# Chunked recurrence: the inversion's block rows in 8 transfers per part, and the inverses stored ahead of the tile's other transfers

### What is the reference?

```python
def step(carry, x):
    S_f, S_s = carry
    S_f = fdt[..., None, None] * S_f
    S_s = sdt[..., None, None] * S_s
    err_f = vt - jnp.einsum('bhk,bhkv->bhv', kt, S_f)
    err_s = vt - jnp.einsum('bhk,bhkv->bhv', kt, S_s)
    bkt = bt[..., None, None] * kt[..., :, None]
    S_f = S_f + bkt * err_f[..., None, :]
    S_s = S_s + bkt * err_s[..., None, :]
    S_fc = _cap(S_f + rf * S_s)
    S_sc = _cap(S_s + rf * S_f)
    ot = fgt[..., None] * jnp.einsum('bhk,bhkv->bhv', qt, S_fc) + sgt[..., None] * jnp.einsum('bhk,bhkv->bhv', qt, S_sc)
    return ((S_fc, S_sc), ot)
_, o = jax.lax.scan(step, (S0, S0), xs)
```

### What does the change do?

`nblk_s` gets a layout in which a part's four tiles lie side by side in each of the 128 rows, so that one transfer brings a block row of all four (1,024 pieces of 16 numbers in place of 256): 8 transfers of 64 KB per part in place of 32 of 16 KB. `nb` is ordered row, tile, column. From the third part on, the inversion starts one group earlier. `store_part` is issued before the store of a tile's output, without waiting for the state of the groups, and the wait for its landing stands between the tile's factors and its blocks.

```diff
-        nblk_s = dram("nblk_s", (T, NB // 2, 2 * SUB, H0, 2 * SUB))
+        nblk_s = dram("nblk_s", (8, P, T // 8, H0, 2 * SUB))
...
-        PART_AT = 2
+        PART_AT = (2, 2, 1, 1, 1, 1, 1, 1)
...
                 for j in range(NB):
-                    q, part_ = j // 2, slice(SUB * (j % 2), SUB * (j % 2) + SUB)
-                    for t in range(PT):
-                        sp.dma_start(nb[j:P:NB, t, :].rearrange("h (s o) -> h s o", o=SUB), nblk_s[PT * c + t, q, part_, :, part_].rearrange("s h o -> h s o")).then_inc(nb_in, 16)
+                    rows, part_ = slice(SUB * j, SUB * j + SUB), slice(SUB * (j % 2), SUB * (j % 2) + SUB)
+                    sp.dma_start(nb[j:P:NB, :].rearrange("h (n o) -> h n o", o=SUB), nblk_s[c, rows, :, :, part_].rearrange("s t h o -> h (s t) o")).then_inc(nb_in, 16)
...
+            for i in range(2, T):
+                c = i // PT
+                if i % PT == 0:
+                    store_part(c)
+                store_tile(i - 2)
+                sp.wait_ge(av_mm, 4 * i - 4)
+                sp.wait_ge(s_new, 4 * i - 4)
                 load_tokens(i)
                 load_right(i)
                 load_left(i)
+                if i % PT == 0:
+                    sp.wait_ge(inv_out, 32 * (c + 1))
                 load_blocks(i)
                 load_ends(i)
-            for i in range(2, T):
-                store_tile(i - 2)
-                sp.wait_ge(av_mm, 4 * i - 4)
-                sp.wait_ge(s_new, 4 * i - 4)
-                c = i // PT
-                if i % PT == 0:
-                    store_part(c)
-                    sp.wait_ge(inv_out, 32 * (c + 1))
-                load_tile(i)
                 if i % PT == 0 and c + 1 < T // PT:
                     load_part(c + 1)
...
-                dve.wait_ge(nb_in, 16 * NB * PT * (c + 1))
+                dve.wait_ge(nb_in, 16 * NB * (c + 1))
...
-                        q -= PART_AT
+                        q -= PART_AT[part]
```

More of the change, by code:

```diff
@@ L607, in layer_kernel @@
         inv_mem = res[:, :, :].rearrange("p t d -> p (t d)")
-        nb = inv_mem[:, 0:PT * SUB * SUB].rearrange("p (t n) -> p t n", t=PT)
+        nb = inv_mem[:, 0:PT * SUB * SUB]
         tb = inv_mem[:, PT * SUB * SUB:2 * PT * SUB * SUB].rearrange("p (t n) -> p t n", t=PT)
@@ L769, in chunk_sync @@
             load_part(1)
[L771 to L776, removed]
             def store_tile(i):
@@ L785, in chunk_sync @@
                 sp.wait_ge(s_new, 4 * i - 4)
-                c = i // PT
+                load_tokens(i)
+                load_right(i)
+                load_left(i)
                 if i % PT == 0:
-                    store_part(c)
                     sp.wait_ge(inv_out, 32 * (c + 1))
-                load_tile(i)
+                load_blocks(i)
+                load_ends(i)
                 if i % PT == 0 and c + 1 < T // PT:
@@ L824, in chunk_pool @@
                 pool.wait_ge(ss_kept, 8 * i + 8)
-                pool.dma_start(nblk_s[i].rearrange("q r h o -> (q r) (h o)"), ssa[:, n, :, :].rearrange("p h o -> p (h o)")).then_inc(nblk_out[n], 16)
+                pool.dma_start(nblk_s[i // PT, :, i % PT, :, :].rearrange("p h o -> p (h o)"), ssa[:, n, :, :].rearrange("p h o -> p (h o)")).then_inc(nblk_out[n], 16)
                 if i == ZERO_AT:
@@ L1258, in inverse_row @@
             def inverse_row(c, s_):
-                rows, lower_ = tb.rearrange("p t (s o) -> p t s o", o=SUB), nb.rearrange("p t (s o) -> p t s o", o=SUB)
+                rows, lower_ = tb.rearrange("p t (s o) -> p t s o", o=SUB), nb.rearrange("p (s t o) -> p t s o", t=PT, o=SUB)
                 sh = [P, PT, s_, s_]
```

### What did one profiled run look like?

The page is one execution under the profiler, slowest core; times in us unless marked ns, Lnnn a source line. Parts: engine busy times, 40 slices in busy tenths (PEclk is TensorE's granted clock), DMA queues, the critical chain, the costliest instruction groups (busy, mean ns, idle before and its releaser), DMA issues. The chain is left out here.

```text
span 3192.4 us, 69022 instructions
## 1 busy us (share of the span) xinstructions
PE 2731.8 (86%) x24597; PEld 1857.6 (58%) x24613; DVE 2355.7 (74%) x4311; ACT 1636.0 (51%) x4014; POOL 1359.8 (43%) x2167
## 2 busy tenths in 40 slices
PE   0889996749999999999999999999576688888888
PEld 0654444647777777777777777777574552222223
DVE  7968888937878588685877858766597467777775
ACT  0469996834444444344443434444385445555555
POOL 1112222115656556565665656656474214211111
PEclk9989997969999999999999999999798779999999
DMA  2026657851222313313223132222386212111111
GB/s 61 1 96 245 242 237 242 281 105 35 78 50 61 82 39 79 70 40 84 58 60 69 39 84 65 53 64 77 109 288 202 84 37 44 31 21 23 25 23 28
DMA packets 463053, 288.40 MB, mean 90 GB/s; under 512 B 378323, under 2 KB 422931, under 8 KB 453907
## 3 DMA queue, kind: packets, MB, share of 16 engines
q1 hardware_dynamic: 453494, 254.57, 29.3%
q10 hardware_dynamic: 4608, 16.78, 1.7%
q0 software_dynamic: 4608, 12.59, 1.2%
HBM read 153.83 MB, written 129.99 MB: 89 GB/s over the span
## 5 line engine op out<-in xcount | busy, mean ns | idle before, releaser
L2514 DVE TENSOR_REDUCE mx<-banks 128x2 f32<-128x1024 f32 (+3 forms) x384 | 358.2, 956 | 107.4 <-PE banks L1958 76.2
L2219 ACT ACTIVATE probs<-banks 128x1024 f32<-128x1024 f32 (+3 forms) x384 | 306.2, 810 | 247.2 <-PE banks L1980 230.0
L1744 POOL TENSOR_SCALAR_AFFINE_SELECT probs<-probs 128x256 f32<-128x256 f32 x256 | 104.0, 407 | 524.9 <-ACT probs L2219 524.6
L869 POOL TENSOR_SCALAR xc<-xc,halves 128x64 f32<-128x64 f32 (+1 forms) x256 | 193.9, 758 | 286.7 <-DVE xc L1358 274.1
L1182 ACT COPY xs<-banks 64x128 f32<-64x128 f32 (+1 forms) x384 | 113.4, 295 | 307.7 <-PE banks L1003 306.1
L1837 PE MATMUL banks<-wproj,xnT 128*128 128x512 f32 x512 | 264.8, 599 | 1.7 <-DVEq L495 0.6
L1168 ACT COPY ssm<-banks 16x64 f32<-16x64 f32 (+2 forms) x896 | 215.8, 241 | 57.1 <-PE banks L972 45.0
L1207 ACT COPY ah<-banks 128x768 f32<-128x768 f32 x128 | 102.2, 798 | 269.1 <-PE banks L1038 269.1
L1038 PE MATMUL banks<-stk,tw 128*128 128x192 f32 x1024 | 219.0, 361 | 0.5 <-DVE tw L1363 0.5
L1980 PE MATMUL banks<-q_less,k_parts 64*128 64x512 bf16 (+3 forms) x768 | 133.4, 344 | 83.2 <-DVE mx L2514 62.1
L876 POOL TENSOR_TENSOR ag<-ah,gt_sb 128x512 f32<-128x512 f32 x128 | 162.2, 1267 | 93.3 <-ACT ah L1207 93.1
(11 more groups left out here) (360 smaller groups left out, 6589.4 us busy)
## 6 DMA issues: line engine op xcount, KB each, us to landing
proj_s<-prj SPq DMA_DIRECT2D x32, 2048.0 KB, 6.8
qkv_t<-proj_s SPq DMA_DIRECT2D x32, 1536.0 KB
ka<-proj_s ACTq DMA_DIRECT2D x32, 512.0 KB, 5.0
mem_s<-o_sb SPq DMA_DIRECT2D x32, 512.0 KB, 2.6
om<-mem_s SPq DMA_DIRECT2D x32, 512.0 KB, 3.9
om<-proj_s SPq DMA_DIRECT2D x32, 512.0 KB, 4.9
nblk_s<-ssa POOLq DMA_DIRECT2D x32, 256.0 KB, 4.1
blk_s<-res SPq DMA_DIRECT2D x16, 512.0 KB, 4.1
```

Of the source, the lines that this page charges most:

```text
L869: pool.tensor_scalar(inverse_of(k, lv + 1)[:, :, w:2 * w], inverse_of(k, lv), halves[:, lv, 1:2], None, ALU.mult).then_inc(half_set, 1)
L2219: act.activation(probs[:, s % 2, :, at:at + w], slot_of((kind, s, k))[:, :, 0:w], ACT.Exp, scale=D1 ** -0.5).then_inc(b_read, 1)
L2514: dve.tensor_reduce(mx[:, s % 2, c, :, t:t + 1].rearrange("p e a -> p (e a)"), slot_of((kind, s, k))[:, :, 0:w], AX, ALU.max).then_inc(a_r ...
```

### How long did it take before?

| | |
|---|---|
| median of 3 runs | 3196.78 us (3194.24 to 3200.65) |
| profiled execution, its span | 3194.22 us, 3192.4 us |
| chunk loop in the span | from about 694 to 2262 us |
| PE busy, whole span | 2731.8 us (86%) |
| DVE busy, whole span | 2355.7 us (74%) |
| PE waits at L963 for a tile's transfers (520 to 2270 us) | 18.1 us in 10 waits, longest 3.1 us |
| mean granted clock, share of full speed | 0.942 |
| transfers `res<-nblk_s` (L683) | 256 of 16 KB, median 2.2 us to landing |

### What was predicted before the run?

The prediction took SP's queue at each part's first tile to disturb the 47.12 us pace, losing 54 us. It expected 18 us back for waits and about 25 for slow clock, 43 in all: 3154 us, between 3142 and 3174.

### What happened to the run time?

Faster: a run takes 1.3% less time than it did.

The changed kernel takes 3157.06 us (3155.55 to 3158.74, four runs) against 3197.09 us for the kernel before (3194.24 to 3200.65): ratio 0.9874, with a 95% interval of 0.9857 to 0.9891, 40 us less. The predicted 3154 us is 3 us from it. The profiled execution after took 3157.78 us, its span is 3155.9 us.

The account below looks back on a forecast made before the run.

Parts of the forecast that it names:

- What bounded the loop: Chunk loop: steady 47.12 us a tile, disturbed by SP's queue at each part's first tile; 54 us lost in 28 tiles.
- The sum: Loop, tiles 3 to 31: of 54 us lost, 18 back for PE's waits and about 25 of the other 36, 43 in all.
- the second term: Loop: the slow clock behind PE's waits, about 25 us expected back of the other 36 us lost.
- inverses one group earlier: From the third part on: inverses ready 47.12 / 4 = 11.8 us earlier.
- their landing hidden behind other issues: SP's queue at a part's first tile: the 6.3 us between store and tokens is hidden behind other issues.
- 16 us of queue given back: SP's queue, next part's loads: eight issues in place of 32, at 0.68 us each, give back about 16 us.
- where I had put 6 to 8: Tile 8: last issue some 6 to 8 us earlier, against a wait of about 3 us, so the wait goes.
- The strongest way to the other side: Loop: long 1,024-piece transfers delay the next tile's transfers and the inversion; waits return, about 3205 us; chance of slower 0.03.

### Why was the prediction right?

**What bounded the loop.** I said that the pace of the engines, 47.12 us a tile, is disturbed by the transfers of the first tile of a part, and that the slow clock behind PE's waits costs more than the waits. Both held. The main cause of the 40 us is that PE no longer stands still at the tiles where a new part's inverses are needed: its waits for a tile's transfers in the loop fell from 18.1 us in ten waits to 1.6 us in one, and with them went 27.6 us of slow matmuls (PE busy 1460.75 us before, 1433.18 us after, for the same work, at a mean clock of 0.97 and 0.99). Outside the tiles that hold such a wait or follow one, each loop has three slow stretches of 1.6 to 1.8 us, so the gain does not lie there. The time comes back when the wait is put back: in a variant of the changed kernel whose waits were all gone, waits of 5 to 6.5 us at four other tiles, 23.2 us in all, made the loop 44.8 us longer and the kernel 0.9987 of the one before, against 0.9863 without them.

**The sum.** It was 18 us for the waits and about 25 us for the clock, 43 in all. Measured were 16.5 and 27.6 us, and the loop, by the first and last tile, is 43.9 us shorter. The kernel gained 40 us by the medians; that the prediction came within 3 us of the time is in part luck, since the first tile alone comes up to 10 us earlier or later from profile to profile.

The Trainium skill bears on the second term: its page "TensorE: Matmul & The Clock Gate", section "Part 1: The HAM clock gate", says that the array's clock is halved when it has been idle and is released again by activity. The traces agree in that: 0.50 during and behind a wait, 1.00 again later.

**The early start was underrated, the other two were overrated.** I credited three things side by side: inverses one group earlier, their landing hidden behind other issues, and 16 us of queue given back by 8 issues in place of 32. The pieces do not add up like that. Alone, each is worth next to nothing: 8 transfers alone 0.9987 of the kernel before, the new order alone (the inverses' store first, the wait for its landing only ahead of the tile's blocks) 0.9988, the early start alone 0.9980. Without the early start the other two together give 0.9948. The early start with either of them gives the whole, 0.9862 with the 8 transfers and 0.9874 with the new order. So the early start is the one piece that cannot be left out, and it needs one relief of the queue, whichever. The 16 us of issue that I counted were really saved (21.7 to 6.3 us per part), and the last transfer of tile 8 left 8.7 us sooner after the output store where I had put 6 to 8. But the 32 issues cost next to nothing once they begin some 5 us sooner before PE's start of the first tile: they then push the next tile's transfers by only 2 to 3 us, which that tile's slack takes up (last issue after 42 to 46 us, PE ready after 47.4).

**Why the early start alone fails.** With the inversion one group earlier and nothing else changed, PE's waits at the first tiles of parts fell from 15.0 to 5.6 us, and those at the tiles behind them rose from 3.1 to 15.1 us. The wait at the first tile had been a shelter for the tile behind it: with it PE was ready for that tile 49.1 to 51.7 us after it began the first, without it after 47.5 us, and the last of that tile's transfers is issued after 47 to 49 us either way (at one tile 51.8). It was a chain of two tight places in one queue, and taking the first away uncovers the second.

**One part did not gain.** I said that the early start comes only from the third part on, and drew no conclusion for the second. Its first tile, tile 4, waited 1.4 us before and 1.6 us after, and tiles 4 and 5 together took 99.5 and 99.3 us. The store of the inverses put first helps little if they are not ready: with the new order alone it went 1.0 us before the output's store at tile 8 and held that back, and the kernel took 0.9988 of the time before. With the early start in that part too the wait goes and the two tiles take 5 us less, yet on one chip the kernel took 3151.6 us against 3151.3 us, and in the two profiled executions the 5 us are used up by slow stretches of the clock that follow no wait (four tiles against one). That these cause the equal medians is likely, not shown.

**The strongest way to the other side** was that transfers of 1,024 small pieces run long and hold up the next tile and the inversion. They do not: eight of 64 KB take 6.3 us of the queue, 0.79 us each against 0.68 us for those of 16 KB, and their median time to landing is 2.7 us against 2.2 us. The list of DVE's waits in the loop has none for them.

The Trainium skill's page "DMA: Bandwidth & Descriptors", section "Rules for kernel authors", advises to issue a transfer early and wait for it late. The kernel with the new order alone shows the limit of it: the store could not be issued early, since its data came late, and moving the wait for its landing brought 0.9988.

### What carries over to other kernels?

Where a single queue issues everything in program order, look at what is due at which moment and at what the entry in front of it waits for. Moving the producer by one step was worth more than issues three times shorter (on top of the new order 0.9988 became 0.9874 with the one, 0.9948 with the other), and it showed only together with one relief of the queue, so a piece tested alone and found worthless may still be the one that matters. Price a wait of PE at its length and the slow matmuls behind it: here 1.0 us cost 2.7 us in all, and 5.2 to 6.5 us cost 8 to 12 us.

### What was not expected of the hardware?

The clock also falls where PE has not waited for anything. In the changed kernel tile 20 took 48.75 us (1610.71 to 1659.46 us) in place of 47.12, with no wait of PE for a transfer. The table by stretch (PE's busy time, clock, DMA share, GB/s) and the timeline of PE:

```profile
1600.00:1608.00 8.00, 7.68 (x91) 1.00 0.13 14
1608.00:1616.00 8.00, 8.00 (x57) 0.79 0.25 86
1616.00:1624.00 8.00, 7.69 (x101) 1.00 0.16 53
```

```profile
1610.59 2.70 PE L1035 MATMUL banks<-stk,tw 128*128 128x192 f32 x8
1613.22 1.64 PE L969 MATMUL banks<-kqt 64*128 64x256 f32 x8
```

PE was busy throughout and still ran at 0.79 on average; the eight matmuls of L1035 took 2.70 us, at full clock they take 1.57. Each such dip costs about 1.65 us, and the four profiles of the changed kernel, with the early start in the second part or without, have one to four of them. The Trainium skill's page "TensorE: Matmul & The Clock Gate", section "Part 1: The HAM clock gate", has the full clock for a busy array. The measurement differs, and it decides; why this array loses the clock is left open. It is also what blurs the comparison of kernels that differ by 5 us.
